# A graph and attention kernel whose first stretch is cut into two passes, with the mix one group further ahead of the steps

**Profile.** One profiled execution on the slowest core, in us unless ns is written; L12 is line 12 of the kernel. 1 busy time (PEld: TensorE's weight loads), 2 busy tenths in 40 slices (PEclk: granted clock), 3 DMA queues, 4 the chain that ended last, 5 costly groups with the idle time before them and its releaser, 6 DMA issues.

```text
span 2174.2 us, 36374 instructions
## 1 busy us (share of the span) xinstructions
PE 1825.2 (84%) x9283; PEld 1381.8 (64%) x9283; DVE 1443.3 (66%) x3688; ACT 1069.3 (49%) x3294; POOL 1358.1 (62%) x1102
## 2 busy tenths in 40 slices
PE   6999638888888888888888888888887789999991
PEld 5556326666666666666666666666654469889981
DVE  6989326667676666676767667667666757445574
ACT  2444334555455555555555555555554345555550
POOL 5000588888888877778888888887700344754276
PEclk9999768989898888899988999889899889999995
DMA  8999364555566555566656655556519644655464
GB/s 199 293 279 283 89 154 115 148 149 152 145 157 153 142 146 145 147 156 153 168 143 156 155 153 147 148 149 150 137 43 246 179 122 137 170 154 149 134 180 120
DMA packets 312783, 344.97 MB, mean 159 GB/s; under 512 B 127407, under 2 KB 270490, under 8 KB 309455
## 3 DMA queue, kind: packets, MB, share of 16 engines
q1 hardware_dynamic: 169765, 198.42, 32.8%
q0 software_dynamic: 135840, 137.77, 26.6%
q10 hardware_dynamic: 6975, 6.45, 1.0%
HBM read 254.64 MB, written 86.69 MB: 157 GB/s over the span
## 4 chain that ended last, share of the span: by engine, by line
PE 50%; DVE 16%; issue 10%; POOL 9%; DMA 9%; ACT 2%; DVEq 2%; SPq 2%; ACTq 0%; POOLq 0%
PE bank L710 48%; POOL wexp L663 7%; DMA wexp<-func_rows,a_src 5%; DVE acc L1879 4%; DVEq L1879 2%; DMA g_all<-sorted_d 2%; DVE work L1638 1%; DVE rel_oh L1774 1%; DMA rel_oh<-rel_d 1%; DVE wexp L1464 1%; SPq L406 1%; POOL g_all L697 1%; PE bank L1047 1%; PE bank L858 1%; ACT work L1179 1%
## 5 line engine op out<-in xcount | busy, mean ns | idle before, releaser
L663 POOL DMA_INDIRECT wexp<-func_rows,a_src x850 | 1065.2, 1253 | 440.6 <-issue 198.3
L710 PE MATMUL bank<-wexp,onehot 125*125 125x257 f32 x1700 | 589.9, 449 | 85.3 <-DVE acc L1879 80.6
L1879 DVE SCALAR_TENSOR_TENSOR acc<-acc,corr,bank 125x257 f32 x850 | 400.1, 471 | 349.5 <-PE bank L710 286.4
L1201 ACT ACTIVATE onehot<-iota_r,a_rel 125x125 f32<-125x125 f32 x850 | 335.2, 394 | 460.2 <-PE bank L710 457.1
L710 PEld LDWEIGHTS bank<-wexp,onehot 125*125 125x125 f32 x1700 | 319.9, 211 | 230.4 <-ACT onehot L1209 125.3
L1209 ACT ACTIVATE onehot<-onehot,a_p 125x125 f32<-125x125 f32 x850 | 327.9, 386 | 0.6 <-DVE a_p L1839 0.6
L687 POOL DMA_INDIRECT sorted_d<-acc,work x100 | 122.7, 1227 | 219.8 <-DVE acc L2014 139.8
L710 PE MATMUL bank<-g_all,wexp 128*128 128x128 f32 x1840 | 226.9, 277 | 2.8 <-ACT g_all L1342 1.8
L710 PEld LDWEIGHTS bank<-g_all,wexp 128*128 128x128 f32 x1840 | 216.2, 193 | 4.8 <-ACT g_all L1342 2.2
L710 PE MATMUL bank<-work,w_s 128*128 128x250 f32 x800 | 205.8, 379 | 12.9 <-ACT work L1192 12.9
L697 POOL DMA_INDIRECT g_all<-y_d,work x100 | 130.7, 1307 | 120.9 <-DVE g_all L2184 68.7
(11 more groups left out here) (271 smaller groups left out, 2514.7 us busy)
## 6 DMA issues: line engine op xcount, KB each, us to landing
rel_oh<-rel_d SPq DMA_DIRECT2D x50, 531.2 KB, 6.2
wexp<-in_attr SPq DMA_DIRECT2D x25, 896.0 KB
sorted_d<-spare SPq DMA_DIRECT2D x72, 256.0 KB
g_all<-sorted_d SPq DMA_DIRECT2D x115, 128.0 KB
y_d<-g_all SPq DMA_DIRECT2D x115, 128.0 KB
wexp<-func_rows,a_src POOLq DMA_INDIRECT x850
work<-xn_rows SPq DMA_DIRECT2D x38, 224.0 KB
xnT_d<-work SPq DMA_DIRECT2D x25, 250.0 KB, 8.5
```

The costliest lines, as they stand in the source:

```text
L663: pool.indirect_dma_start(ring[:, n % RING, :], None, func_rows, bass.IndirectOffsetOnAxis(ap=a_src[:, n // CS, n % CS:n % CS + 1], axis=0 ...
L710: return pe.matmul(o, l, r, start=first, stop=last_, **kw)
L1201: act.activation(onehot[:, n % AHEAD, :], iota_r[:], ACT.Abs, bias=a_rel_v[:, n:n + 1], scale=-1.0).then_inc(s("far"), 1)
L1879: v.scalar_tensor_tensor(to, to, corr[:, k % 2, y:y + 1], bank[3 + n % 2][0:R, 0:D + 1], ALU.mult, ALU.add).then_inc(s("summed"), 1)
```

**Starting point.**

| | us |
|---|---|
| Time, median of 3 runs (2172.21 to 2176.39) | 2173.14 |
| Time of the profiled execution | 2175.95 |
| Its span | 2174.2 |
| PE busy | 1825.2 |
| VectorE busy | 1443.3 |
| GpSimd busy | 1358.1 |
| ScalarE busy | 1069.3 |
| GpSimd, step rows (850 gathers) | 1065.2 |

**Computes.**

```python
def _L0_gnn_ref(h, w, snorm_n, edge_src, edge_dst, W_self, W_func, W_att):
    h_s = h @ W_self.T
    z = h @ W_func.T
    concat_z = jnp.concatenate([z[edge_src], z[edge_dst], w], axis=-1)
    e = jax.nn.leaky_relu(concat_z @ W_att.T, negative_slope=NEG_SLOPE)[:, 0]
    ...                     # softmax over the edges of each node: alpha
    agg = jax.ops.segment_sum(alpha[:, None] * z[edge_src], edge_dst, num_segments=N)
    ...
def _L0_mix_ref(x, Wq, ...):
    q_phi, k_phi = _phi(q), _phi(k)                    # q = x @ Wq + bq, k = x @ Wk + bk
    kv = jnp.einsum('blhd,blhe->bhde', k_phi, v)       # v = x @ Wv + bv
    k_sum = k_phi.sum(axis=1)
    z = 1.0 / (jnp.einsum('blhd,bhd->blh', q_phi, k_sum) + 1e-06)
    out = jnp.einsum('blhd,bhde,blh->blhe', q_phi, kv, z)
    ...                     # Wo, layernorm, two-layer relu block, layernorm
xn = _layernorm(x, axis=-1)
x = x + _L0_gnn_ref(xn, ...) + _L0_mix_ref(xn[None], ...)[0]
```

**Patch.** The first stretch becomes two passes. The first computes normalised rows, columns and function rows, and the edge dot products of 8 of the 25 parts of the attributes. The second loads columns and normalised rows again from memory, computes k and phi(k), sums phi(k) times the normalised rows (in place of v) in two banks, and takes the other 17 parts of the edges. W_v is then applied once to the transposed sum, and ScalarE's copy of v goes away. The loads of the mix weights move into the second pass. GpSimd gathers 27 step rows (in place of 17) before it waits for the edge dot products. In the steps, body i holds the second half of the mix of group i + 1 and the first half of group i + 2; a body of index -1 stands ahead of the first step and goes along with 34 positions of the score stage, without steps. The last body has only the end of the mix of the last group.

```diff
-ROTATION = (0, 1, 3, 4, 5, 6)
+ROTATION = (0, 1, 3, 4, 5)
 PRODUCTS = [("blocks", 0, 0), ("blocks", 0, 1)] + [(kind, g, j) for i in range(1, GROUPS + 1) for kind, g, j in
-            [("func", i - 1, 0), ("func", i - 1, 1), ("kv", i - 1, 0), ("kv", i - 1, 1)]
-            + ([("index", i - 8, 0)] if 8 <= i < 12 else [])] + [("spread", k, h) for k in range(PART) for h in range(2)]
+            [("func", i - 1, 0), ("func", i - 1, 1)] + ([("index", i - 8, 0)] if 8 <= i < 12 else [])] + [
+            ("kv", g, j) for g in range(GROUPS) for j in range(2)] + [("spread", k, h) for k in range(PART) for h in range(2)]
...
+        n_again = [w(4 + k, [128, 2, GROUP]) for k in range(LN)]
+        sum_s, sum_t = w(8, [128, 2, D]), w(9, [128, 2, D])
...
-                if g + ATTRS - 1 < GROUPS:
-                    attr_in(g + ATTRS - 1)
-                if 4 <= g < 4 + LOADS_MIX:
-                    mix_weights(g - 4)
+                if g % 3 == 2 and g // 3 < EARLY_ATTR:
+                    attr_in(g // 3 + ATTRS - 1)
...
+            def kv_in(g):
+                k = g % LN
+                if g < LN:
+                    sp.wait_ge(s(f"rows_out{k}"), 32 * GIN[k])
+                sp.wait_ge(s(f"tiles_out{g % XB}"), 16 * (g // XB + 1))
+                freed(sp, s("p1_kv"), 2 * (g - LN + 1))
+                load(f"group_in{k}", n_again[k].rearrange("p c n -> p (c n)"), xnT_d[g])
+
+            def rows_again(g):
+                sp.wait_ge(s(f"rows_out{g % LN}"), 32 * (g // LN + 1))
+                if g < PB:
+                    sp.wait_ge(s(f"f_out{g}"), 32 * FOUT[g])
+                freed(sp, s("p1_sum"), 2 * (g - PB + 1))
+                load_rows(f"f_out{g % PB}", p_x[g % PB][:, :, 0:D], rows_of(xn_rows, g))
+
+            for g in range(LN - 1):
+                kv_in(g)
+                if g < PB:
+                    rows_again(g)
+            for g in range(GROUPS):
+                c = g + EARLY_ATTR + ATTRS - 1
+                if c < GROUPS:
+                    attr_in(c)
+                if g < LOADS_MIX:
+                    mix_weights(g)
+                if g + LN - 1 < GROUPS:
+                    kv_in(g + LN - 1)
+                if g + PB < GROUPS:
+                    rows_again(g + PB)
+                if g == GROUPS - EARLY_ATTR + 1:
+                    sp.wait_ge(s("attr_used"), GROUPS)
+                    load("ew_out", ew_d.rearrange("t e -> (t e)").rearrange("(p k) -> p k", p=R), ew_n)
 
...
+            mix_in(1)
+            self_out(0)
+            whole_in(0)
             for i in range(GROUPS):
+                if i < GROUPS - 2:
+                    mix_in(i + 2)
                 if i < GROUPS - 1:
-                    mix_in(i + 1)
-                self_out(i)
+                    self_out(i + 1)
                 if i < GROUPS - 1:
                     run_in(2 * i + 2)
                     relative_in(2 * i + 2)
-                if i:
-                    mix_out(i - 1)
-                whole_in(i)
+                if i < GROUPS - 1:
+                    mix_out(i)
+                    whole_in(i + 1)
...
-            for n in range(RUN):
+            free = ATTR0 // ROW
+            for n in range(free):
...
-                    mm(to[0:R, :], n_xT[g % XB][:, c, j * R:(j + 1) * R], wkv_s[:, c, :], c == 0, False,
+                    mm(to[0:R, 0:D], n_again[g % LN][:, c, j * R:(j + 1) * R], wkv_s[:, c, 0:D], c == 0, False,
                        skip_group_check=True)
...
-                    last = mm(bank[7][:, c * 129:(c + 1) * 129], p_phi[g % PB][:, j, c * 128:(c + 1) * 128],
-                              p_v[g % PB][j][:, c, :], False, False, skip_group_check=True)
+                    last = mm(bank[7 - c][:, 0:D + 1], p_phi[g % PB][:, j, c * 128:(c + 1) * 128],
+                              p_x[g % PB][:, j, 0:D + 1], False, False, skip_group_check=True)
...
-                    kv_part(i - 1, 0)
-                    kv_part(i - 1, 1)
...
+            for i in range(GROUPS + 2):
+                if i < GROUPS:
+                    kv_part(i, 0)
+                    kv_part(i, 1)
+                if i == 1:
+                    pe.wait_ge(s("scored"), 2 * GROUPS)
+                    pe.transpose(bank[2][0:BLOCKS, 0:R], sc[:], ident[0:R, 0:R]).then_inc(s("look_ps"), 1)
+                if i >= 2:
+                    kv_sum(i - 2, 0)
+                    kv_sum(i - 2, 1)
...
+                    if i < 0:
+                        scores(i * ZS + z)
+                    else:
+                        step(i * ZS + z)
 
             def body(i, more=True):
                 steps(i, 0, 1)
                 if more:
-                    queries(i + 1)
+                    queries(i + 2)
                 steps(i, 1, 3)
                 for f in range(FC):
-                    hidden(i, f)
+                    if i + 1 < GROUPS:
+                        hidden(i + 1, f)
...
-                down(i, 0, 0)
+                if i + 1 < GROUPS:
+                    down(i + 1, 0, 0)
...
+            pe.wait_ge(s("kvbd"), 2)
+            for d in range(2):
+                for c in range(2):
+                    last = pe.transpose(bank[3][:, d * D + c * 128:d * D + (c + 1) * 128], sum_s[:, c, d * 128:(d + 1) * 128], ident[:])
+            last.then_inc(s("kv_done"), 1)
...
+            pe.wait_ge(s("kvbd"), 3)
+            for c in range(2):
+                for d in range(2):
+                    last = mm(bank[4][:, c * 128:(c + 1) * 128], sum_t[:, d, c * 128:(c + 1) * 128],
+                              wkv_s[:, d, D + c * 128:D + (c + 1) * 128], d == 0, d == 1)
...
-            for n in range(-LEAD, 0):
+            for n in range(-LEAD, -ZS):
                 scores(n)
-            for i in range(GROUPS):
-                body(i, i < GROUPS - 1)
+            for i in range(-1, GROUPS):
+                body(i, i < GROUPS - 2)
...
-                freed(act, s("p1_sum"), 2 * (g - PB) + j + 1)
-                act.activation(p_v[g % PB][j][:, :, 0:128], kv[:, D:2 * D].rearrange("p (c n) -> p c n", c=2),
-                               ACT.Copy).then_inc(s("p1_v"), 1)
...
+                if g % 3 == 2 and g // 3 < EARLY_ATTR:
+                    p1_edges(g // 3)
...
+            for g in range(GROUPS):
+                kv_phi(g)
+                if EARLY_ATTR + g < GROUPS:
+                    p1_edges(EARLY_ATTR + g)
...
+                v.tensor_copy(sum_s[:, c, :], bank[7 - c][:, 0:D]).then_inc(s("kvbd"), 1)
+            v.wait_ge(s("kv_done"), 2)
+            v.tensor_copy(sum_t.rearrange("p d n -> p (d n)"), bank[3][:, :]).then_inc(s("kvbd"), 1)
+            v.wait_ge(s("kv_done"), 3)
+            for c in range(2):
+                t.did(v.scalar_tensor_tensor(kvbd[:, c, :], bv_bc[:, c * 128:(c + 1) * 128], bank[7 - c][:, D:D + 1],
+                                             bank[4][:, c * 128:(c + 1) * 128], ALU.mult, ALU.add))
...
+                    if n < 0:
+                        continue
+                    if n == 0:
+                        v.wait_ge(s("cleared"), 3)
```

More of the change, by code:

```diff
@@ L250, in build @@
         ones_p = sb("ones_p", [128, 128], BF16)
-        p_v = [[spare[0:R, (2 * k + j) * 258:(2 * k + j + 1) * 258].rearrange("p (c n) -> p c n", c=2) for j in range(2)]
-               for k in range(2)] + [[p_v3[:, j, :].rearrange("p (c n) -> p c n", c=2) for j in range(2)]]
+        p_x = [spare[0:R, 516 * k:516 * (k + 1)].rearrange("p (j n) -> p j n", j=2) for k in range(2)] + [p_v3[:]]
         l_self = sb("l_self", [R, 2, D])[:]
@@ L677, in _ @@
                                         ).then_inc(s("ew_in"), 16)
-            for n in range(RUN, STEPS):
+            for n in range(free, STEPS):
                 step_rows(n)
@@ L759, in kv_part @@
             def kv_part(g, j):
+                pe.wait_ge(s(f"group_in{g % LN}"), 32 * GIN[g % LN] + 16 * (g // LN + 1))
                 bank_read("kv", g, j)
@@ L785, in _ @@
             pe.wait_ge(s("v_ones"), 2 * PB + FB + 3)
-            mm(bank[7][:, 0:258], zeros[:, 0:128], zeros[:, 0:258], True, False, skip_group_check=True)
-            for i in range(GROUPS + 3):
+            for c in range(2):
+                mm(bank[7 - c][:, 0:D + 1], zeros[:, 0:128], zeros[:, 0:D + 1], True, False, skip_group_check=True)
+            for i in range(GROUPS + 1):
                 if i < GROUPS:
@@ L808, in _ @@
                     last.then_inc(s("tab_ps"), 1)
-            mm(bank[7][:, 0:258], zeros[:, 0:128], zeros[:, 0:258], False, True,
-               skip_group_check=True).then_inc(s("kv_done"), 1)
+            for i in range(GROUPS + 2):
[9 more added lines that the diff above has]
+            for c in range(2):
+                last = mm(bank[7 - c][:, 0:D + 1], zeros[:, 0:128], zeros[:, 0:D + 1], False, True, skip_group_check=True)
+            last.then_inc(s("kv_done"), 1)
             pe.wait_ge(s("spread"), 2)
@@ L817, in _ @@
                               True, True)
-            last.then_inc(s("look_ps"), 1)
```

(168 more changed lines are left out.)

22 lines of the change are left out of this document (7 added, 15 removed).

**After the run.** The edit cost 4.6% of the run time.

The changed kernel takes 2269.81 us (median of 10 runs, 2266.64 to 2279.2), the kernel before 2171.69 us (median of 10, 2166.11 to 2179.99): a ratio of 1.0461, with a 95% interval of 1.044 to 1.0482. It is 98 us slower. The profiled execution spans 2259.7 us, before 2174.2 us, 85.5 us more.

The account below looks back on a forecast made before the run. The prediction took the DMA engines, already full, to bound the first stretch and GpSimd's gathers to pace the steps. First step 40 us later, minus 12 and 15 given back, made 13 us slower: 2186 us, range 2157 to 2206 (8 in 10).

Parts of the forecast that it names:

- The step that failed: First stretch: 12.8 MB of second loads at 290 GB/s add 44 us, so the sums end at about 277, not 233.
- The rate of 290 GB/s: First stretch: DMA engines taken as full at about 290 GB/s, share 0.99; this rate priced the second loads.
- From the last sum to the first step about 75 us: Ahead of the steps: about 75 us against 79 before, putting the first step near 352 instead of 312.
- Given back: 12 us by the full ring: By the first step GpSimd fills all 51 slots, before about 43; 8 gathers at 1.55 us are 12 us.
- Given back: 15 us at the end of the steps: After the last gather, 50 steps run without most of the mix; they and its leftover shrink by about 15 us.
- The way to the other side: Denser second pass: sums by 255, first step by 325, early gathers and shorter end won, about 2158 us; faster: 0.30.

**Why the prediction was wrong.**

The forecast was 2186 us, 13 us slower, with a range of 2157 to 2206; measured were 2269.81 us, 98 us slower. The direction was right, the size was far off. At the start of the last step 79 us of the loss were there, where the forecast had 13, and all of that difference came in ahead of the first step.

**The step that failed: the last k-v sum ends at about 277 us, the old 233 plus 44 us for 12.8 MB of second loads at 290 GB/s.** It ended at 341.7 us, 108 us later than before and not 44. The larger fault is a term that the sum doesn't have. It takes the old stretch as if the two passes together were as dense as the one pass, and so puts the cut itself at nothing. With 10.5 of the 12.8 MB left out the last sum came 33 us earlier, at 309.0 us. So the second loads cost about what the forecast gave them (by the same ratio 40 us for all of them, an estimate), and 76 us of the 108 stay without nearly all of them.

**The rate was misread too.** The rate of 290 GB/s was that of loads and stores together. From 136 to 190 us of the kernel before, 307 GB/s were 211 GB/s of loads and 96 of stores. In the second pass, which has only loads, the DMA engines moved 213 GB/s at a share of 1.02. Adding 4.6 MB of stores to that pass raised the rate to 238 GB/s and moved the last sum by less than 1 us. At 213 GB/s the 12.8 MB would be 60 us and the last sum at 293 us (an estimate), still 49 us short of the measured one. Nor was the stretch before short of loads: VectorE waited 2.2 us in all for attributes from 60 to 235 us, and TensorE was busy for all of the 54 us in which the DMA engines moved most. In those 54 us TensorE held the stretch, not the DMA engines that the prediction named.

**The main cause of the 98 us is the cut into two passes, not the second loads alone.** The mix moved further ahead, with the first stretch left in one pass, took 2169.45 us, a ratio to before of 0.9998 (0.9973 to 1.0023). With 10.5 of the 12.8 MB of second loads left out the kernel still took 2235.23 us, 61 us over the kernel before beside it (2173.83 us); these loads account for 35 us. That the rest is lost overlap is read from the traces; no run tested it apart from the new form of the sums. The first pass lasts to 156 us, with TensorE busy for 63% and VectorE for 74% of its 60 to 150 us; the DMA engines move 281 GB/s there, at a share of 0.96, of which 108 are loads. What paces this pass wasn't tested. The second lasts 186 us: to about 310 us it waits for loads, with TensorE busy for 69% of the time and VectorE for 58%, and for the last 30 us TensorE takes the remaining groups, 4.4 us each (the sums of two in a row start at 318.80 and 323.15 us), while the DMA engines are half idle. At that pace 25 groups are 109 us; behind a first pass of 156 us they end at 265 us at the earliest (an estimate), 32 us later than before, even if no load is waited for. Before, TensorE did both kinds of work in one stretch, with the loads, the stores and VectorE's work beside it. With 12 of the 25 attribute parts in the first pass in place of 8 the whole stayed the same (2268.35 us): the edge products were stored 17 us earlier, and TensorE alone then took 45 us for the end in place of 30.

**From the last sum to the first step about 75 us.** It was 83 us, before 79; off by 8 us, and not what decided. The body ahead of the first step isn't free either: in the kernel with the mix further ahead alone the first step came 16 us later, one wait of it 22.5 us for columns whose load stands behind the edge tables in the program of the queue.

**Given back: 12 us by the full ring.** The way from the first step to the last gather shrank by 23 us (1260 to 1237). Of this the fuller ring accounts for about what was forecast: with the mix further ahead alone, which also fills the ring before the first step, the same way took 1247 us, 13 us less. The other 10 us go with a slightly faster pace of the gathers, 710 in 1100 us in place of 704, which the forecast didn't have; its cause wasn't tested.

**Given back: 15 us at the end of the steps.** The way from the last gather to the last step shrank by 10 us (58 to 48; the prediction had read 61 for it, from a gather that wasn't the last: that one starts at 1571.9 us, not 1568.9). With the mix further ahead alone it shrank by 9 us. The mechanism was right, the term 5 us too large.

**The way to the other side.** It asked for a second pass that was denser than assumed, with the sums done by 255 us. By the estimate above TensorE alone would have needed until 265 us, and even with nearly all second loads left out they were done at 309 us. The gathers under the second pass, which that case counted on, were 27 and then stopped: GpSimd waited 125.8 us in one piece for the edge products.

The Trainium skill, "DMA: Bandwidth & Descriptors", section "Measured (HBM→SBUF, 128 partitions, SWDGE, issued from GpSimd)", gives 341 GB/s for a transfer of 1 MB and 425 GB/s for 16 MB. The rates measured here lie below both: stretches of loads at a share of 1 ran at 209 to 224 GB/s, and at 253 GB/s in the stretch of the kernel before that loads the expert weights (1634 to 1684 us). These loads were issued from SyncE, many at a time, so no run here shows the page's own case; for this kernel the measured rates decide.

**What to carry to other kernels.**

A rate of the DMA engines is worth something only with its mix. Split the bytes of a full stretch into loads and stores by the issue rows before you price new loads, and look at the waits to see whether any engine is held up by them: a DMA share near 1 didn't mean that here. But the price of the new loads was the smaller part. A stretch in which DMA engines, TensorE and VectorE are all near their limits is a good one: cutting it into passes of different kinds can leave each pass with one limit and idle the rest, so the sum of the passes' own limits, each taken by itself, is what to compare with the stretch before. Work off the limit in one pass (here sums without loads at the end) should stand beside the loads of that pass, not behind them; no run here tried this.

**What the runs showed of the hardware.**

- Stores ran beside the loads of the second pass without a cost that shows: 4.6 MB of stores in a stretch at a DMA share of 1.02 raised 213 GB/s to 238, with the last sum at the same time (340.9 and 341.7 us). In the first pass, with some 173 GB/s of stores, 4.1 MB more of loads went with 10 us more at 286 GB/s in total.
- Loads into SBUF came to much the same rate in four stretches at a DMA share of 1: 211 GB/s with 96 GB/s of stores, 213 in the second pass without stores and with 20 gathers, 224 from 264 to 300 us without gathers, 209 mostly in rows of 8 KB. It isn't a constant: 253 GB/s were reached while expert weights were loaded, and where more stores stood beside them there were fewer loads at a full share (186 from 70 to 190 us before, at 290 in total; 108 in the first pass, at 281). What sets this rate was not found out.
- The granted clock was 1.00 in the old first stretch, where TensorE was busy for 54 to 59 of each 60 us, and 0.80 and 0.79 in the long windows of the two passes, where it was busy for 63% and 69% and waited between its bursts (in the second pass for loads); it was 1.00 again in the last 30 us, where it worked without a gap. The same 8 products of a sum took 2.00 us there and up to 3.35 us in the second pass. As TensorE waited for loads in that pass, no part of the 98 us was shown to come from this, and none was ruled out.
